# Attention of a fused transformer kernel: every second copy of the transposed probabilities is made by VectorE

**Profiler page.** How to read it: one execution, slowest core, us unless ns; L and a number is a source line. 1 busy time by engine, 2 the same in 40 slices (tenths; PEclk the granted TensorE clock), 3 DMA queues, 4 the chain that set the end, 5 groups by cost and what they waited for, 6 DMA issues and landing times. The chain is left out here.

```text
span 825.9 us, 15714 instructions
## 1 busy us (share of the span) xinstructions
PE 645.8 (78%) x4678; PEld 494.6 (60%) x4679; DVE 392.9 (48%) x1093; ACT 375.7 (45%) x889; POOL 223.6 (27%) x257
## 2 busy tenths in 40 slices
PE   6569987878775513999999999999069668998774
PEld 5444455656564513988998999888036345655442
DVE  0463356757675392111211111111452686699994
ACT  0033346555653142656655665555133635444442
POOL 0031001010100012333434344334040814165554
PEclk9789969999999555999999999999578588866665
DMA  7120000000001541154224522712410000000000
GB/s 204 81 80 2 2 1 2 1 2 0 0 0 45 209 175 20 32 143 143 38 43 136 147 33 51 233 34 33 126 38 1 0 1 0 2 17 17 17 17 23
DMA packets 25328, 44.34 MB, mean 54 GB/s; under 512 B 4643, under 2 KB 20731, under 8 KB 23132
## 3 DMA queue, kind: packets, MB, share of 16 engines
q1 hardware_dynamic: 18718, 34.72, 12.6%
q0 software_dynamic: 6576, 9.19, 6.6%
HBM read 33.51 MB, written 10.38 MB: 53 GB/s over the span
## 5 line engine op out<-in xcount | busy, mean ns | idle before, releaser
L898 PE MATMUL bank<-gathered_T,w 128*128 128x128 f32 x1056 | 128.2, 280 | 9.2 <-issue 8.2
L898 PEld LDWEIGHTS bank<-gathered_T,w 128*128 128x128 f32 x1056 | 126.2, 196 | 13.6 <-issue 10.4
L907 PE MATMUL bank<-w,hidden 128*128 128x256 f32 x528 | 124.9, 379 | 0.0
L846 ACT ACTIVATE hidden<-bank,b 128x128 f32<-128x128 f32 x264 | 95.1, 367 | 28.2 <-PE bank L898 12.1
L907 PEld LDWEIGHTS bank<-w,hidden 128*128 128x128 f32 x528 | 95.2, 190 | 10.2
L871 DVE TENSOR_TENSOR expert_out<-bank,b 128x256 f32<-128x256 f32 x33 | 14.0, 425 | 154.5 <-PE bank L907 124.3
L807 POOL DMA_INDIRECT h_rows<-weighted,scatter_tokens x34 | 54.3, 1598 | 37.0 <-DVE weighted L873 36.1
L339 DVE TENSOR_REDUCE row_max<-bank 114x4 f32<-114x456 f32 x64 | 39.9, 624 | 26.1 <-PE bank L393 26.1
L846 ACT ACT_TABLE_LOAD x33 | 42.3, 1283 | 21.9 <-issue 19.2
L298 ACT ACTIVATE probs<-probs 114x456 f32<-114x456 f32 x64 | 37.4, 584 | 22.2 <-DVE probs L343 22.0
L418 PE MATMUL bank<-identity,probs 114*114 114x114 f32 x256 | 37.0, 285 | 9.0 <-ACT probs_T L303 9.0
(11 more groups left out here) (216 smaller groups left out, 1153.0 us busy)
## 6 DMA issues: line engine op xcount, KB each, us to landing
w<-in_w SPq DMA_DIRECT2D x16, 1024.0 KB, 7.1
patches_T<-in_patches SPq DMA_DIRECT2D x3, 768.0 KB, 21.4
x_rows<-moe_rows SPq DMA_DIRECT2D x1, 1881.0 KB
h<-in_h_base SPq DMA_DIRECT2D x1, 1824.0 KB
h_rows<-h SPq DMA_DIRECT2D x1, 1824.0 KB
h<-h_rows SPq DMA_DIRECT2D x4, 456.0 KB
out<-out_tile SPq DMA_DIRECT2D x16, 114.0 KB
b<-in_b SPq DMA_DIRECT2D x8, 128.0 KB, 7.2
```

The lines of the kernel that those rows point to most:

```text
L846: act.activation(HB[:, i, :], bank[i % 4][:, at:at + 128], ACT.Gelu, bias=B1[:, s, i:i + 1]).then_inc(hid_ready, 1)
L898: mm = pe.matmul(bank[i % 4][:, at:at + 128], W1[:, s, k, i * 128:i * 128 + 128], GXT[:, k, :], start=k == 0, stop=k == KT - 1)
L907: mm = pe.matmul(bank[5][:, 0:C], HB[:, i, :], W2[:, s, i, :], start=i == 0, stop=i == HT - 1)
```

**Old kernel.**

- time, median of 3 runs: 836.72 us (833.0 to 837.35)
- the profiled execution, its own time: 828.85 us
- its span in the profile: 825.9 us
- granted TensorE clock, mean: 0.846 of 2.4 GHz
- TensorE busy in the span: 645.8 us (78%)
- VectorE busy: 392.9 us (48%)
- ScalarE busy: 375.7 us (45%)
- copies of transposed probabilities, L303: 64 on ScalarE, 34.2 us

**Computes.**

```python
h = tokens(x); h = concatenate([h, txt], axis=1)          # (16, 114, 256)
h = h + attention(layernorm(h))                            # the change is here
h = h + mixture_of_experts(layernorm(h))                   # 8 experts, top 2
h = h + second_attention(layernorm(h))
h = h + sparse_linear(layernorm(h))

def attention(x):                                          # 16 heads of 16
    q, k, v = split(x @ Wqkv + bqkv)
    att = q @ k.T / sqrt(16)
    att = softmax(where(causal, att, -inf), axis=-1)
    return concat_heads(att @ v) @ Wproj + bproj
```

**Patch.** ScalarE now copies only tiles 0 and 2 of each quarter. VectorE copies tiles 1 and 3, those in bank 5: of quarter 0, 1 and 2 behind the shifts of tiles 1 and 3 of the next quarter, and of quarter 3 between two of its divisions by the row sums. Each of the two engines counts its copies in its own semaphore, and TensorE waits for the one that belongs to the bank, and for both ahead of the product.

```diff
--- before.py
+++ after.py
@@ -272,7 +272,7 @@
             YNT = psb("y_normed_T", [128, KT, GT])
             vT_in_psum, v_ready = sem("vT_psum"), sem("v_ready")
             s_in_psum, s_shifted, max_made, p_ready = sem("s_psum"), sem("s_shifted"), sem("max_made"), sem("p_ready")
-            pT_in_psum, pT_ready = sem("pT_psum"), sem("pT")
+            pT_in_psum, pT_by_scalar, pT_by_vector = sem("pT_psum"), sem("pT_by_scalar"), sem("pT_by_vector")
             y_in_psum, yT_ready, yrow_in_psum, y_normed, rd_made = (sem(n) for n in ("y_psum", "yT", "yrow_psum", "y_normed", "rd_made"))
             ynT_in_psum, ynT_ready, proj_in_psum, h_added, st_made = (sem(n) for n in ("ynT_psum", "ynT", "proj_psum", "h_added", "a_stats_made"))
 
@@ -300,7 +300,7 @@
                     def move_probs(g, q, b):
                         n = 4 * q + b
                         act.wait_ge(pT_in_psum, g * 16 + n + 1)
-                        act.activation(PTR[:, q % 2, b, :], bank[4 + n % 2][0:T, 0:GT], ACT.Copy).then_inc(pT_ready, 1)
+                        act.activation(PTR[:, q % 2, b, :], bank[4 + n % 2][0:T, 0:GT], ACT.Copy).then_inc(pT_by_scalar, 1)
 
                     def move_y(g, q):
                         act.wait_ge(y_in_psum, g * NQ + q + 1)
@@ -322,7 +322,8 @@
                             move_normed(g - 1)
                         for q in range(NQ):
                             for b in range(GB):
-                                move_probs(g, q, b)
+                                if b % 2 == 0:
+                                    move_probs(g, q, b)
                                 if q + 1 < NQ:
                                     exp_scores(g, q + 1, b)
                             move_y(g, q)
@@ -344,6 +345,10 @@
                                           MX[:, b, :].rearrange("p (h a) -> p h a", a=1).to_broadcast([T, HQ, T]),
                                           ALU.subtract).then_inc(s_shifted, 1)
 
+                    def move_probs(g, q, b):
+                        dve.wait_ge(pT_in_psum, g * 16 + 4 * q + b + 1)
+                        dve.tensor_copy(PTR[:, q % 2, b, :], bank[5][0:T, 0:GT]).then_inc(pT_by_vector, 1)
+
                     def norm_y(g, q):
                         dve.wait_ge(yrow_in_psum, g * NQ + q + 1)
                         y = bank[7][0:T, :].rearrange("p (h b d) -> p h b d", h=HQ, b=GB)
@@ -368,11 +373,15 @@
                                 norm_y(g, 0)
                             for b in range(GB):
                                 shift_scores(g, q, b)
+                                if q and b % 2:
+                                    move_probs(g, q - 1, b)
                             if late and q == 0:
                                 norm_y(g - 1, NQ - 1)
                             if late and q == 1:
                                 add_to_h(g - 1)
                         norm_y(g, 1)
+                        for b in range(1, GB, 2):
+                            move_probs(g, NQ - 1, b)
                         norm_y(g, 2)
 
                     groups(dve, body)
@@ -400,7 +409,7 @@
                             if q >= 2:
                                 pe.wait_ge(v_ready, g * NQ + q - 1)
                             elif late:
-                                pe.wait_ge(pT_ready, g * 16)
+                                pe.wait_ge((pT_by_scalar, pT_by_vector)[q % 2], g * 8)
                             for h in range(HQ):
                                 r = (HQ * q + h) * T
                                 mm = pe.transpose(bank[4 + q % 2][0:T, h * 128:h * 128 + 128], KV[:, r:r + T], ID[:, :])
@@ -410,7 +419,7 @@
                         for b in range(GB):
                             n = 4 * q + b
                             if n >= 2:
-                                pe.wait_ge(pT_ready, g * 16 + n - 1)
+                                pe.wait_ge((pT_by_scalar, pT_by_vector)[n % 2], g * 8 + n // 2)
                             else:
                                 pe.wait_ge(v_ready, g * NQ + NQ)
                             pe.wait_ge(p_ready, g * 16 + n + 1)
@@ -419,7 +428,8 @@
                             mm.then_inc(pT_in_psum, 1)
 
                     def apply_probs(g, q, late):
-                        pe.wait_ge(pT_ready, g * 16 + 4 * q + 4)
+                        pe.wait_ge(pT_by_scalar, g * 8 + 2 * q + 2)
+                        pe.wait_ge(pT_by_vector, g * 8 + 2 * q + 2)
                         if q:
                             pe.wait_ge(yT_ready, g * NQ + q)
                         elif late:
```

**Outcome.** The kernel now needs 3.1% more time.

| | before | with the change |
|---|---|---|
| time, median | 837.04 us (4 runs, 833.0 to 841.82) | 862.9 us (4 runs, 859.79 to 868.47) |
| ratio | | 1.0314 (95% interval 1.0237 to 1.0391) |
| the profiled execution, its own time | 828.85 us | 862.0 us |
| its span | 825.9 us | 859.0 us |
| granted TensorE clock, mean | 0.846 | 0.816 |

The kernel became slower by 25.9 us. The profiled span grew by 33.1 us, of which the stage of the change has 27.3; the other two parts moved by 3.5 and 2.4 us, and later profiles show such parts between 420.6 and 427.6 us and between 147.1 and 149.5 us in kernels that don't differ there.

The account below looks back on a forecast made before the run. VectorE was taken to bound attention's middle quarters, the stage being serial with what follows. Delays of 0.7 + 1.4 + 1.4 = 3.5 us a group, 14 us for four, some 12 us after overlap, gave 848.5 us, between 841.5 and 854 us.

Parts of the forecast that it names:

- quarters 1 and 2: Attention groups: VectorE's second copy behind its last shift starts the product with the values 1.4 us later in each quarter.
- additions to h: Quarter 0: both copies stand ahead of these additions, which end 0.7 us later; the product and next shifts move about as much.
- last quarter: No shifts left; copies run on two engines, but transposes wait for each copy as before: about nothing.
- way to the other side: Freed exponentials and the last quarter's copies let TensorE skip 1.18 us waits, two a group: about 832 us; faster by over 0.5%: 0.05.
- The engine that bounds: Attention's middle quarters: VectorE, 1.26 us for a score tile, is slower than ScalarE, 584 + 545 ns.
- The price of a copy: VectorE's copy of a transposed probability tile out of PSUM, estimated from its subtraction and ScalarE's copy: 0.6 us.
- The terms of the sum: Delays per attention group: 0.7 + 1.4 + 1.4 = 3.5 us; 14 us for four, some 12 us after VectorE overlap.

**Why the prediction missed the size.**

**What it said.** It forecast 848.5 us, 12 us slower: VectorE is the slower of the two engines in the middle quarters, its two added copies there make the product with the values wait (1.4 us in each of quarters 1 and 2, 0.7 us by way of the additions to h, nothing in the last quarter), four times over, and the stage is serial with the rest. Its way to the other side, that TensorE might skip its waits of 1.18 us, did not come about: the wait ahead of the product of quarter 1 grew to 2.10 us. Measured were 862.9 us, 25.9 us slower.

**The main cause.** Two costs of about equal size. The copies that VectorE makes between and behind its shifts delay the products with the values; and the waits that this opens on TensorE bring its granted clock down to one half for long stretches of each group, which costs the other half. The number that shows the first: with TensorE's waits filled by products that nothing reads, so that the clock stayed at 1.00, the third group took 38.57 us against 35.23 before, 3.34 us more. The number that shows the second: with such products in the waits of quarters 1 and 2 alone, and VectorE's and ScalarE's work as it was, the kernel took 850.68 us (ratio to the kernel before 1.0135, interval 1.0101 to 1.0168) instead of 862.9 (1.0314, 1.0237 to 1.0391). The same products in the kernel before gave nothing (1.0014, 0.9973 to 1.0055). With more of them, so that the loop (the second to fourth group) ran at a clock of 1.00 throughout, the attention stage took 164.0 us, against 176.2 with the change and 148.9 before: 12.2 of the 27.3 us were clock in these profiles, and 15.1 us stayed.

**The engine that bounds: right.** The product of quarter 1 started 0.17 us ahead of the end of the last shift before, and 0.64 us behind it with the change, with VectorE's copy in between; the copy ended 0.10 us ahead of the product.

**The price of a copy: nearly right.** 0.6 us was estimated, and it takes 626 ns; but it moves VectorE's next instruction by 0.55 us only, as the records overlap. The Trainium skill, "VectorE: DVE Perf Modes", in the section on the TRN2 errata, gives a PSUM-to-SBUF operation 120 cycles plus one for each element at 0.96 GHz; as an estimate from that page, 456 elements would be 600 ns. The trace has 626 ns and decides.

**The terms of the sum, at full clock: nearly right.** Forecast and measured: quarter 1, 1.4 and 1.39 us; quarter 2, 1.4 and 1.36 us; last quarter, about 0 and 0.15 us; additions to h with the product of quarter 0, 0.7 and 0.44 us. Together 3.5 and 3.34 us. The forecast multiplied by four and took 2 us off for overlap; four times 3.34 would be 13.4 us, and the stage with the clock held in the loop was 15.1 us longer. The first group took 6.3 us more and not 3.3 (it has no additions to h, and its clock was 0.81 and not held); the other three took 8.9 us more and not 10.0, as the second group of the kernel before had itself lost 1.1 us to the clock.

**The step that failed: the sum took every duration of TensorE as it was, and so put the clock's part at nothing.** The prediction added the delays of VectorE and multiplied them by four, with TensorE's work between the waits at the length of the rows before. In the changed kernel the granted clock of the loop's groups is 0.88, 0.81 and 0.88, where it was 0.95, 1.00 and 1.00: behind a wait of 2.10 us the mask products took 1.77 instead of 0.98 us, the score products 1.90 instead of 1.07, and other products with the values 1.75 instead of 1.00. The step from the product of quarter 1 to that of quarter 2 grew by 3.24 us, of which, by the kernel with the clock held, 1.36 is order and 1.88 clock; that from 2 to 3 by 1.55 us, 0.15 and 1.40. The Trainium skill, "TensorE: Matmul & The Clock Gate", section "HAM oscillation — how this bites in real kernels", describes matmul bursts between waits that bring the clock down so that the next burst runs at the lower rate. The traces here agree in kind, with waits of 2.1 us at most where it fell.

**Whether the place or the load of VectorE decides.** The place decides a part: with VectorE's copies each one shift earlier and the clock held, the third group took 2.14 us more than before instead of 3.34. That the other 2.14 us come from the added work wherever it stands isn't shown; no third place was tried. Without the unused products that order still took 857.5 us (ratio 1.0235, 1.0181 to 1.0288), since TensorE waits there as long (2.09 us) and its clock falls as before. With only tile 1 copied by VectorE the kernel took 846.34 us (ratio 1.0087, 1.0048 to 1.0125), with the steps from the product of quarter 0 to that of 1 and from 1 to 2 longer by 0.55 and 0.54 us where the clock was up.

**What stays open.** What exactly makes the clock fall: waits of 1.2 to 1.5 us left it up in the third and fourth group of the kernel before, while in its second group one of 1.51 us stands ahead of a product that took 1.20 us and of transposes at half clock. The split of the 25.9 us into order and clock is known from profiles of one execution each, and by the whole times only within the intervals: the ratio of 1.0314 fell to 1.0203 with unused products in all the waits, about 9 us, and to 1.0135 with those of quarters 1 and 2 alone, 15 us.

**What to carry to other kernels.**

Before moving work from one engine to another, compare them in the stage that matters: here ScalarE had less to do for each tile than VectorE (584 + 545 ns against about 1.26 us), although both were busy 45 to 48% of the span. And where a change lengthens the waits of TensorE in a stage that runs at full granted clock, price its own work at half clock too: forecast the sum at either clock, and see from an experiment with unused products in the waits which of the two applies. Such products only tell the causes apart; here they never brought the kernel back to where it was.

**What was unexpected of the hardware.**

Filling TensorE's waits with work that nobody reads made the changed kernel faster by 12 us (862.9 to 850.68). Filling only the waits of quarters 1 and 2 left one fall of the clock in each group of the loop, behind the transposes of the values: the waits of 1.24 and 0.56 us there had left it at 1.00 in the kernel before (where the step from the product of quarter 3 to that of the next quarter 0 took 18.03 us) and in two of three groups with the change alone, but now it stood at 0.50 from about 196 to 203 us, and the step took 20.0 to 21.1 us. Whether the clock falls behind a wait depends on more than that wait.
